# Splitting the first context load over two queues, moving the query weights to GpSimd's queue, and six warming products for eight

### Which function is being tuned?

```python
query = jnp.einsum('bnc,dc->bnd', ctx, Wq) + bq      # ctx: 4 x 512 x 256, Wq: 128 x 256
key = jnp.einsum('bnc,dc->bnd', ctx, Wk) + bk
energy = jnp.einsum('bnd,bmd->bnm', query, key)
attention = jax.nn.softmax(energy, axis=-1)
x = x + jnp.einsum('bln,bmn->blm', layernorm(x), attention)
h = layernorm(x)
gate = silu(h @ fp8(gate_w) * gate_scale)            # 512 -> 1536
up = h @ fp8(up_w) * up_scale
x = x + (gate * up) @ fp8(down_w) * down_scale       # 1536 -> 512
```

### What does the change do?

The first context part of batch 0 is loaded in two halves of 64 partitions, one as the first issue of SyncE's queue and one as the first issue of ScalarE's. The query weights are issued by GpSimd, ahead of its constants. The wait for the first part counts both halves. Six warming products run in place of eight.

```diff
-WARM_UP = 8
+WARM_UP = 6
...
-            sp.dma_start(wT[:, 0:CT, :], wqk[0]).then_inc(wT_landed[0], 16)
+
+            sp.dma_start(ctxT[0:P // 2, 0, :], ctx_cols[0, 0:P // 2, 0, :]).then_inc(ctx_landed[0][0], 16)
             load_ctx(0, 1)
             sp.dma_start(consts[:], cols).then_inc(consts_landed, 16)
...
         @block.gpsimd
         def _(pool):
+            nc.gpsimd.dma_start(wT[:, 0:CT, :], wqk[0]).then_inc(wT_landed[0], 16)
             nc.gpsimd.memset(ident[:], 0.0).then_inc(consts_step, 1)
...
-            act.dma_start(ctxT[:, 0, :], ctx_cols[0, :, 0, :]).then_inc(ctx_landed[0][0], 16)
+            act.dma_start(ctxT[P // 2:P, 0, :], ctx_cols[0, P // 2:P, 0, :]).then_inc(ctx_landed[0][0], 16)
             act.dma_start(wT[:, CT:2 * CT, :], wqk[1]).then_inc(wT_landed[1], 16)
...
-                        pe.wait_ge(ctx_landed[b][k], 16)
+                        pe.wait_ge(ctx_landed[b][k], 16 if b or k else 32)
```

### Where does the old version spend its time?

The page is one execution under the profiler, slowest core; times in us unless marked ns, Lnnn a source line. Parts: engine busy times, 40 slices in busy tenths (PEclk is TensorE's granted clock), DMA queues, the critical chain, the costliest instruction groups (busy, mean ns, idle before and its releaser), DMA issues.

```text
span 345.8 us, 4297 instructions
## 1 busy us (share of the span) xinstructions
PE 340.4 (98%) x1409; PEld 157.5 (46%) x1409; DVE 218.6 (63%) x346; ACT 176.3 (51%) x266; POOL 131.6 (38%) x94
## 2 busy tenths in 40 slices
PE   8999999999999999999999999999999999999995
PEld 5454544544444444444444444444444444444442
DVE  0699888989978888856556527654653553243246
ACT  2578769760765664634377363555823323422230
POOL 1066624075000100016069725714993029980001
PEclk9999999999999999999999999999999999999999
DMA  7999799385332002200000220000013002420003
GB/s 237 425 416 413 301 387 367 116 238 140 122 113 70 0 2 65 57 0 0 0 0 1 62 61 3 0 0 0 0 45 77 0 2 90 183 91 0 2 0 121
DMA packets 12493, 36.35 MB, mean 105 GB/s; under 512 B 2368, under 2 KB 2624, under 8 KB 10688
## 3 DMA queue, kind: packets, MB, share of 16 engines
q1 hardware_dynamic: 12192, 35.80, 29.3%
q10 hardware_dynamic: 288, 0.39, 0.3%
HBM read 26.75 MB, written 4.19 MB: 90 GB/s over the span
## 4 chain that ended last, share of the span: by engine, by line
PE 96%; DVE 2%; DMA 1%; issue 0%; DVEq 0%
PE bank L1065 24%; PE bank L1064 24%; PE bank L1013 16%; PE bank L1074 11%; PE bank L1073 11%; PE bank L964 4%; PE bank L977 4%; PE bank L992 2%; DMA ctxT<-in_ctx_cols 1%; DVE attnT L745 1%; DVE attnT L740 1%; PE bank L1056 0%; DVEq L739 0%
## 5 line engine op out<-in xcount | busy, mean ns | idle before, releaser
L657 DVE SCALAR_TENSOR_TENSOR attn<-bank,scales,attn 128x512 f32<-128x512 f32 x48 | 36.0, 749 | 73.9 <-PE bank L1065 71.3
L1064 PE MATMUL bank<-hT,gate_q 128*128 128x512 f16 x192 | 72.8, 379 | 0.0
L1065 PE MATMUL bank<-hT,gate_q 128*128 128x512 f16 x192 | 72.8, 379 | 0.0
L1064 PE MATMUL bank<-hT,up_q 128*128 128x512 f16 x192 | 72.8, 379 | 0.0
L1065 PE MATMUL bank<-hT,up_q 128*128 128x512 f16 x192 | 72.8, 379 | 0.0
L903 ACT ACTIVATE f_hi<-attn 128x512 f16<-128x512 f32 x46 | 29.0, 630 | 82.1 <-DVE attn L657 82.1
L1073 PE MATMUL bank<-down_q,f_hi 128*128 (+1 forms) x184 | 69.7, 379 | 0.0
L1074 PE MATMUL bank<-down_q,f_lo 128*128 (+1 forms) x184 | 69.7, 379 | 0.0
L662 DVE TENSOR_TENSOR f_lo<-attn,f_hi 128x512 f16<-128x512 f32 x46 | 44.2, 961 | 29.9 <-ACT f_hi L903 29.9
L900 ACT ACTIVATE attn<-bank,scales 128x512 f32<-128x512 f32 x48 | 32.7, 681 | 42.4 <-PE bank L1065 42.3
L343 POOL TENSOR_TENSOR magic<-magic,raw 128x1024 f32<-128x1024 f32 x18 | 44.5, 2474 | 15.0 <-ACT raw L768 13.4
(11 more groups left out here) (94 smaller groups left out, 403.8 us busy)
## 6 DMA issues: line engine op xcount, KB each, us to landing
raw<-in_w_all SPq DMA_DIRECT2D x18, 512.0 KB, 6.8
column<-in_w_cols SPq DMA_DIRECT2D x6, 1024.0 KB, 10.9
x_all<-in_x_rows SPq DMA_DIRECT2D x4, 1024.0 KB, 12.2
xT<-in_x_cols SPq DMA_DIRECT2D x4, 1024.0 KB, 8.5
ctxT<-ctxT SPq DMA_DIRECT2D x64, 64.0 KB, 2.0
out_x<-x_all SPq DMA_DIRECT2D x12, 256.0 KB, 2.0
ctxT<-in_ctx_cols SPq DMA_DIRECT2D x7, 256.0 KB, 6.7
hT<-hT SPq DMA_DIRECT2D x16, 64.0 KB, 3.1
```

The source lines that it names most:

```text
L657: nc.vector.scalar_tensor_tensor(fused[:, q, :], gu_bank[q][1][:], col(scales, j * 2 + (IT + q)), silu[:, q, :], ALU.mult, ALU.mult).then_ ...
L1064: mm(dst[:], lhsT, hT_hi[b % 2][:, k, :], start=(k == 0), stop=False)
L1065: t = mm(dst[:], lhsT, hT_lo[b % 2][:, k, :], start=False, stop=(k == KT - 1))
```

### What were the times without the change?

| | before |
|---|---|
| median of three runs | 347.96 us (347.83 to 348.62) |
| the profiled execution's own time | 347.56 us |
| its span, first to last instruction | 345.8 us |
| TensorE busy | 340.4 us, 98% of the span |
| VectorE / ScalarE / GpSimd busy | 63% / 51% / 38% |
| mean granted TensorE clock | 1.000 |

### What did the forecast say?

The prediction took TensorE to bound the kernel; some 0.2 us saved by halving a transfer, with GpSimd's load and the shorter warming costing nothing, summed to minus 0.2 us: 347.7 us, between 347.0 and 349.4.

### What happened to the run time?

Slower: a run takes 0.62% more time than it did.

The changed kernel took 350.0 us (median of 6 runs, 349.77 to 350.21), the kernel before 347.85 us beside it (6 runs, 347.13 to 348.62): slower by 2.15 us, with a ratio of 1.0062 (95% interval 1.0048 to 1.0076). The profiled execution took 350.06 us with a span of 348.3 us, 2.5 us longer than the span of the profiled execution before (345.8 us, in a time of 347.56).

The account below looks back on a forecast made before the run.

Parts of the forecast that it names:

- TensorE bounds the kernel: Whole kernel: TensorE is busy for 98% of the span, so the change can act only before the projections and on their speed.
- The 0.27 us: First twelve projection instructions: 5.39 us where 5.12 was expected, so 0.27 us lost to the second context part.
- two warming products fewer are harmless if the clock is up when the projections start: Warming before the projections: two products fewer end it near 3.7 us, at no cost if the clock is up.
- The sum: Whole kernel: the predicted net effect of the change, minus 0.2 us, giving 347.7 us.
- the strongest case against: First projections: slow rate for about 3 us after six warming products, losing 1.5 us, giving 349.4 us; slower had 0.33.
- the idle stretch is part of that case: Between warming and projections: an idle gap of a microsecond behind six products, with the first projections then at the slow rate.
- GpSimd's load is issued at about 0.4 us and does not gate: Query weights' load at the start: issued at about 0.4 us, taking 3.9 us, landing near 4.3, not holding up the projections.
- halving the first part saves some 0.2 us: First context part's load: halving the transfer should save some 0.2 us, as 256 KB took 4.1 us and 128 KB 3.9.

### Why was the prediction wrong?

The main cause: TensorE ran the first projections at its lower clock. The change ends the warming products (the unread products that TensorE runs before its first data have landed) at 3.97 us, and the projections start at 5.09 us, when the query weights have landed through GpSimd's queue. Behind that idle stretch of 1.13 us the first twelve projection instructions took 7.71 us in place of 5.39, with weight loads of 0.34 us where they had taken 0.19. These 2.32 us and 0.19 us of later start are the 2.51 us between the spans of the two profiled executions; the medians differ by 2.15 us (350.0 against 347.85). The granted clock reads 1.00 throughout, so that it was the clock is read from the spacing of like instructions, 0.85 us and then 0.43, a factor of two.

- **That TensorE bounds the kernel, so that a shift at the front passes to the end: right.** The energies started 2.51 us later and VectorE's closing work 2.52 us later; nothing of it was absorbed in the 328 us between. The 0.27 us that the prediction put down to the wait for the second context part rest on a slip (12 x 0.43 is 5.16, not 5.12, which leaves 0.23); nothing hangs on it.
- **That two warming products fewer are harmless if the clock is up when the projections start: this is the step that failed.** The sum took the condition as met and put the loss at nothing. It was not met: the slow first instructions cost 2.32 us in the profiled execution, and all six executions of the changed kernel lay at 349.77 to 350.21 us. The trace of the kernel before gave the warning: of its eight products' weight loads only the last came down from 333 to 192 ns, and the change takes the last two products away; with six no load took less than 287 ns. (That is a sign, not a condition: where the idle stretch was closed, the profiled execution was fast with no warming load under 289 ns.) The warming also ended at 3.97 us, not near 3.7. With eight warming products put back and the new loads kept, the kernel took 348.22 us (ratio to the kernel before 1.0014, 0.9993 to 1.0035); that also closed the idle stretch.
- **That the strongest case against was slow first projections: right in kind, short in size.** It was priced at 1.5 us, from some 3 us at the lower clock, which gave 349.4 us, the upper end of the range. The slow stretch lasted from 5.09 us to between 9.5 and 10 us, and cost 2.32 us. With 0.33 for slower it had been named and not believed.
- **That the idle stretch is part of that case: right, and its removal took away most of the loss.** With the six products begun at 2.38 us in place of 1.04, so that they ran up to the projections, the changed kernel took 348.22 us against 347.69 of the kernel before (ratio 1.0023, 1.0011 to 1.0036): of the 2.15 us about 0.5 were left, with no product added, though three of eleven executions still lay at 349.08 to 349.57 us. In the other direction, the kernel before with its eight products and a first projection that also waited for the second context part took 350.46 us in the median, with four of seven executions at 350.46 to 350.78 and three at 348.09 to 348.47; that the four ran slow projections is inferred from their times. The number is not shown to be without effect: with six products that ran up to the projections and the old loads, the median was level with the kernel before (348.07 us), but the twelve instructions still took 6.78 us in the execution that was profiled. Six products begun at once, with the old loads and 0.97 us of idle time in the profiled execution, gave anything from 347.25 to 350.3 us.
- **That GpSimd's load is issued at about 0.4 us and does not gate: wrong.** Its time to landing was as taken (3.8 us for 3.9), but it was issued at 1.22 us, with 0.79 us of GpSimd's idle time ahead of it. The weights landed at 5.05 us in place of 4.6 and became what the projections wait for. The start came 0.19 us later for it, and the idle stretch grew. With the weights put back on SyncE's queue, ahead of a half of the context part, the kernel was no better (349.89 us): that half landed late and the start moved to 5.49 us.
- **That halving the first part saves some 0.2 us: mis-sized, and without effect.** The halves landed at 3.3 and 4.1 us where the whole had landed at 4.8, so 0.7 us were saved on a transfer that was no longer the last to land.

The Trainium skill, page "TensorE: Matmul & The Clock Gate", section "Part 1: The HAM clock gate", says that the array's clock is held at the lower level by default and released by activity in time, not by a number of matmuls, and that the point of the change differs from run to run. The runs agree that the number does not decide and that the point moves: six products gave 348.07 us, level with the kernel before (348.09), when they ran up to the projections, and behind a longer idle stretch eight gave over 350.4 us in four of seven executions and under 348.5 in three.

What stays open: why the clock rises early in one execution and late in another of the same kernel. With six products and the old loads the fastest (347.25 us) and the slowest (350.3 us) differ by 3 us, and the traces tell of one execution each. Even eight products and the loads of the kernel before gave one execution at 349.87 us among 31. Nor was it tried why all six executions of the changed kernel were late while those with 0.97 us of idle time were spread.

### What carries over to other kernels?

Let warming products run up to the first product that counts: before shortening them or letting a load slip, look at the idle time between the two. Moving a load to a free queue helps only if it lands no later from there (here 5.05 us against 4.6); the transfer that lands last sets the start, so look for that one first. Read the rate at the start from the durations of like instructions, and take several executions, since the clock can rise before the first product that counts or well behind it.

### What did the runs show of the hardware that was not expected?

Executions of the same kernel lie up to 3 us apart, which is put down to the moment at which TensorE's clock rises: 347.25 to 350.3 us with six products and the old loads, 348.09 to 350.78 us with eight products and an idle stretch opened. In the traces, of one execution each, the weight loads come down to 0.19 us as early as 4.1 us, inside the warming of the kernel before, and as late as 10.75 us, with six products and the old loads. With eight products and the idle stretch opened, the clock rose between the last warming load (0.33 us) and the first loads of the projections (two in 0.30 us), while TensorE was for the most part idle. The granted clock read 1.00 in a microsecond in which the instructions followed each other at half the rate (0.85 us in place of 0.43).

GpSimd's first load was issued 0.5 us later than those of SyncE and ScalarE (1.22 against 0.73 and 0.74 us), and took 3.8 us to land where loads of the same 128 KB from the other two queues took 2.6 to 3.5 us in the same execution. The Trainium skill, page "DMA: Bandwidth & Descriptors", section "SWDGE vs HWDGE vs iDMA", says that the hardware path of SyncE and ScalarE has the faster setup; in this execution the direction agrees. The landing time alone does not show it: before the change the same weights took 3.9 us from SyncE's queue.
